# Layer 1 of two graph layers: aggregating rows of h2 over a split transposed adjacency, with packed loads and another order of work

**Trace summary.** One profiled execution on the slowest core, in us unless ns is written; L12 is line 12 of the kernel. 1 busy time (PEld: TensorE's weight loads), 2 busy tenths in 40 slices (PEclk: granted clock), 3 DMA queues, 4 the chain that ended last, 5 costly groups with the idle time before them and its releaser, 6 DMA issues.

```text
span 89.4 us, 1168 instructions; the slowest of 8 cores (85.8 to 89.4 us)
## 1 busy us (share of the span) xinstructions
PE 76.4 (85%) x417; PEld 66.5 (74%) x417; DVE 63.3 (71%) x151; ACT 30.8 (34%) x59; POOL 24.5 (27%) x26
## 2 busy tenths in 40 slices
PE   5929409999999947899999759999999999999970
PEld 5718307988988726699999457899988987889960
DVE  0012588583778999994689999999698876196480
ACT  5000202526594770630014818870004416023400
POOL 3000040009419997000009980000014000032600
PEclk9999965589999999555999999999999999999999
DMA  0789999997999994000000000000000000000436
GB/s 9 171 217 186 237 307 323 153 66 111 290 342 304 168 309 166 0 0 0 0 0 0 0 7 0 4 0 0 0 0 0 0 7 0 0 0 0 160 110 200
DMA packets 6397, 8.59 MB, mean 96 GB/s; under 512 B 364, under 2 KB 4088, under 8 KB 6392
## 3 DMA queue, kind: packets, MB, share of 16 engines
q1 hardware_dynamic: 6392, 8.53, 38.3%
HBM read 7.48 MB, written 1.05 MB: 95 GB/s over the span
## 4 chain that ended last, share of the span: by engine, by line
PE 38%; issue 27%; POOL 16%; DMA 8%; DVE 5%; SPq 2%; POOLq 0%
PE ps L619 35%; DMA x_in<-x 8%; POOL adj_in L233 7%; POOL x_in L224 5%; POOL rstd L221 4%; PE ps L626 2%; DVE xn L412 2%; DVE nmr L406 1%; DVE st L382 1%; DVE x L609 1%; SPq L188 1%; SPq L185 1%; SPq L184 0%; SPq L186 0%; PE ps L747 0%
## 5 line engine op out<-in xcount | busy, mean ns | idle before, releaser
L221 POOL TENSOR_TENSOR rstd<-ve,neg_half 128x4 f32<-128x4 f32 x4 | 4.6, 1138 | 42.5 <-DVE ve L395 42.5
L233 POOL TENSOR_TENSOR adj_in<-adj_in,mask_all 128x512 f32<-128x512 f32 x8 | 11.5, 1461 | 0.0
L619 PE MATMUL ps<-vh,Ph 128*128 128x258 f32 x32 | 10.0, 334 | 0.4 <-ACT Ph L296 0.4
L619 PE MATMUL ps<-vl,Ph 128*128 128x258 f32 x32 | 9.6, 323 | 0.0
L448 DVE TENSOR_TENSOR Pm<-E,adjT_in 128x512 f32<-128x512 f32 x8 | 8.4, 1080 | 0.7 <-ACT E L292 0.7
L619 PEld LDWEIGHTS ps<-vh,Ph 128*128 128x128 f32 x32 | 7.3, 228 | 0.9 <-ACT Ph L296 0.7
L452 DVE TENSOR_TENSOR Pl<-Pm,Ph 128x512 fp32r<-128x512 f32 x8 | 7.6, 963 | 0.3
L296 ACT ACTIVATE Ph<-Pm 128x512 fp32r<-128x512 f32 x8 | 5.0, 632 | 7.7 <-DVE Pm L448 7.6
L619 PEld LDWEIGHTS ps<-vl,Ph 128*128 128x128 f32 x32 | 7.5, 233 | 0.1
L619 PE MATMUL ps<-wqkT_sb 128*128 128x256 f32 x8 | 3.9, 641 | 3.5 <-DMA wqkT_sb<-wqkT 3.5
L238 POOL TENSOR_TENSOR x<-sv,x 128x256 f32<-128x256 f32 x4 | 2.9, 732 | 14.0 <-ACT sv L314 13.9
(11 more groups left out here) (135 smaller groups left out, 198.2 us busy)
## 6 DMA issues: line engine op xcount, KB each, us to landing
adjT_in<-adjT SPq DMA_DIRECT2D x2, 1024.0 KB, 16.1
adj_in<-adj SPq DMA_DIRECT2D x2, 1024.0 KB, 17.7
wqkT_sb<-wqkT SPq DMA_DIRECT2D x1, 512.0 KB, 9.2
x_in<-x SPq DMA_DIRECT2D x1, 512.0 KB, 10.8
mask_all<-nodemask SPq DMA_DIRECT2D x2, 256.0 KB, 16.2
out<-x SPq DMA_DIRECT2D x2, 256.0 KB, 2.7
out<-x SPq DMA_DIRECT2D x4, 128.0 KB, 2.1
wk_sb<-wk SPq DMA_DIRECT2D x1, 256.0 KB, 3.3
```

Source lines behind the costliest of these rows:

```text
L221: nc.gpsimd.tensor_tensor(rstd[:], ve[:], neg_half[:], ALU.pow).then_inc(rstd_sem, 1)
L233: nc.gpsimd.tensor_tensor(adj_t, adj_t, mask_all[n.number][:], ALU.mult).then_inc(adjm_ready, 1)
L619: mm = nc.tensor.matmul(out_ap, stationary, moving, start=begins and i == 0, stop=ends and i == len(pairs) - 1)
```

**Old kernel.**

- median of 3 runs: 89.99 us (89.27 to 90.08)
- profiled execution, span of its slowest core (its own time): 89.4 us
- spans of the 8 cores in it: 85.8 to 89.4 us
- TensorE busy: 76.4 us (85%)
- VectorE busy: 63.3 us (71%)
- ScalarE busy: 30.8 us (34%)
- GpSimd busy: 24.5 us (27%)
- moved by DMA: 8.59 MB

**Reference program.**

```python
h = relu(layernorm(x))
q, k, v = h @ Wq.T + bq, h @ Wk.T + bk, h @ Wv.T + bv
w = adj * exp(q @ k.T)
x = x + (w / sum(w, axis=2)) @ v
h = relu(layernorm(x))                        # h2
q, k = split(h @ Wqk, 2); v = h @ Wv1
agg = adj @ (k * mask)                        # bij,bjd->bid
w = mask * sum(q * agg, axis=-1) / sqrt(D)
x = x + softmax(w, axis=1)[:, :, None] * v
```

**Change tried.** The adjacency itself, the mask rows and the small weights' rows are no longer loaded. The host packs each input so that every partition reads one contiguous piece; x of the first graph is loaded first. Layer 1 computes agg = adj @ (h2 * mask) from the transposed adjacency, split into a high part (ScalarE) and a low part (GpSimd), and from rows of h2, split by VectorE. It multiplies agg by U = h2 M1 and sums over 256 columns in place of 512. M1 is formed later. The values of the second graph come ahead of the weighted values of the first, its scores behind them. ScalarE now normalises all rows of layer 1. Lines of the diff, cut:

```diff
-            sp.dma_start(wk_sb[:], wk.rearrange("(k p) d -> p k d", p=P)).then_inc(w0_landed, DMA)
-            sp.dma_start(rows_sb[:], rows).then_inc(rows_landed, DMA)
-            sp.dma_start(wq_bq[:, :, 0:D], wq.rearrange("(k p) d -> p k d", p=P)).then_inc(w0_landed, DMA)
             for part, tiles in enumerate(X_PARTS):
-                sp.dma_start(x_in[0][:, tiles], x_rows[0][:, tiles]).then_inc(x_landed[0][part], DMA)
...
+                sp.dma_start(x_in[0][:, tiles], x[0, :, tiles]).then_inc(x_landed[0][part], DMA)
+            sp.dma_start(w0_sb[:], w0).then_inc(w0_landed, DMA)
+            sp.dma_start(wvT_sb[:], wvT).then_inc(wv_landed, DMA)
+            sp.dma_start(x_in[1][:], x[1]).then_inc(x_landed[1][0], DMA)
+            sp.dma_start(adjT_in[0][:], adjT_dram[0]).then_inc(adjT_landed[0], DMA)
+            sp.dma_start(wqkT_sb[:], wqkT).then_inc(wqk_landed, DMA)
...
+            def adjacency_low(n, t):
+                pool.wait_ge(adjh_ready, n.count(T, t + 1))
+                nc.gpsimd.tensor_tensor(adjl[n.number][:, t], adjT_in[n.number][:, t], f32(adjh[n.number][:, t]),
+                                        ALU.subtract).then_inc(adjl_ready, 1)
...
+            pool.wait_ge(x1_ready, second.count(T, 1))
+            for t in range(T - 1):
+                adjacency_low(second, t)
             power(second, ve2, rstd2, var2, rstd2_ready)
+            adjacency_low(second, T - 1)
...
+            for t in range(T):
+                adjacency_high(first, t)
+            act.wait_ge(wv1_landed, DMA)
+            nc.scalar.activation(W1h[:], wv1_sb[:], ACT.Identity).then_inc(w1h_ready, 1)
+            for t in range(T):
+                adjacency_high(second, t)
+            act.wait_ge(pv_psum, T)
             exp_scores(second, 0)
+            normalise2(first, 0)
+            normalise2(first, 1)
             exp_scores(second, 1)
             P_high(second, 0)
-            h2T_high(first, 0)
-            h2T_high(first, 1)
+            normalise2(first, 2)
+            normalise2(first, 3)
             exp_scores(second, 2)
             P_high(second, 1)
             exp_scores(second, 3)
             P_high(second, 2)
+            h2T_high(first, 0)
+            h2T_high(first, 1)
             P_high(second, 3)
...
+            def split_rows(n, t):
+                dve.wait_ge(h2_ready, n.count(T, t + 1))
+                mask = mask_col[:, n.number, t:t + 1]
+                nc.vector.tensor_scalar(rows_h[:, t], h2[:, t], mask, None, ALU.mult).then_inc(rows_h_ready, 1)
+                dve.wait_ge(rows_h_ready, n.count(T, t + 1))
+                nc.vector.scalar_tensor_tensor(out=rows_l[:, t], in0=h2[:, t], scalar=mask, in1=f32(rows_h[:, t]),
+                                               op0=ALU.mult, op1=ALU.subtract).then_inc(rows_l_ready, 1)
...
+                nc.vector.tensor_tensor_reduce(out=w_products[:, t], in0=agg_tile(n, t), in1=U[n.number][:, t],
+                                               scale=mask_scaled[:, n.number, t:t + 1], scalar=0.0,
...
             neg_mean_rstd(second, mom2, rstd2, nmr2, rstd2_ready, nmr2_ready)
-            normalise2(second)
-            row_score(first, 1)
-            row_score(first, 2)
-            row_score(first, 3)
+            for t in range(T):
+                row_score(first, t)
+            for t in range(T):
+                split_rows(second, t)
             h2T_low(second, 0)
             h2T_low(second, 1)
...
+            def project_u(n, t):
+                accumulate(u_tile(n, t),
+                           [pair for q in range(KD) for pair in ((hh[:, q, rows_t], M1h[:, q]),
+                                                                 (hh[:, q, rows_t], M1l[:, q]),
+                                                                 (hl[:, q, rows_t], M1h[:, q]))]).then_inc(u_psum, 1)
+            def aggregate(n, t):
+                for j in range(T):
+                    if t == 0:
+                        pe.wait_ge(rows_l_ready, n.count(T, j + 1))
+                        pe.wait_ge(adjl_ready, n.count(T, j + 1))
+                    mm = accumulate(agg_tile(n, t), [(ah[:, j, rows_t], rows_h[:, j]), (ah[:, j, rows_t], rows_l[:, j]),
+                                                     (al[:, j, rows_t], rows_h[:, j])], begins=j == 0, ends=j == T - 1)
+                mm.then_inc(agg_psum, 1)
...
+            pe.wait_ge(w0_landed, DMA)
             for k in range(KD):
                 mm = accumulate(ps[:, BANK_M0 + k, 0:D + 1],
                                 [(wk_sb[:, q, k * P:(k + 1) * P], wq_bq[:, q]) for q in range(KD)])
             mm.then_inc(m0_psum, 1)
+            pe.wait_ge(const_ready, 3)
+            transposed(xn, BANK_TR[0], hT_psum, xn_ready(first))
...
+            for t in range(T):
+                scores(first, t)
+            pe.wait_ge(vl_ready, 2)
+            transposed(xn, BANK_TR[1], hT_psum, xn_ready(second))
+            project(second)
             pe.wait_ge(wqk_landed, DMA)
-            m1_block(0)
-            transpose_h(first)
-            m1_block(1).then_inc(m1_psum, 1)
...
+            for t in range(T):
+                values(second, t)
...
             for t in range(T):
                 weighted_values(first, t)
...
+            pe.wait_ge(x1_ready, T)
+            transposed(h2, BANK_TR2[0], h2T_psum, h2_rows_ready(first))
+            pe.wait_ge(h2Tl_ready, KD)
+            for t in range(T):
+                project_u(first, t)
+            pe.wait_ge(exp_ready, second.count(T, T))
             for t in range(T):
                 weighted_values(second, t)
...
+                aggregate(first, t)
+            pe.wait_ge(u_ready, 2)
+            transposed(h2, BANK_TR2[1], h2T_psum, h2_rows_ready(second))
+            pe.wait_ge(x1_ready, second.count(T, T))
+            aggregate(second, 0)
+            pe.wait_ge(h2Tl_ready, second.count(KD, KD))
+            log_weights_transposed(first)
+            aggregate(second, 1)
...
             values2(first, 1)
-            values2_beside(first, 2, lambda: log_weights_transposed(second))
-            values2(first, 3)
-            maxima_to_all(second)
+            values2(first, 2, lambda: log_weights_transposed(second))
+            values2(first, 3, lambda: maxima_to_all(second))
+            pe.wait_ge(u_ready, second.count(2, 2))
+            pe.wait_ge(w_ready, second.count(T, T))
             values2(second, 0)
             sum_to_all(second)
```

More of the change, by code:

```diff
@@ L41, in count, with graph_layers_kernel @@
         return self.number * per + k
-def graph_layers_kernel(nc, x, adj, adjT, nodemask, rows, wq, wk, wvT, bv, wqkT, wv1, out):
-    B, N, D = x.shape
-    T = N // P
+def graph_layers_kernel(nc, x, adjT_dram, w0, wvT, bv, wqkT, wv1, out):
+    B, _, T, D = x.shape
+    N = T * P
     KD = D // P
     VC = D + 2
-    ROWS = rows.shape[0]
-    BQ, BK, MASK = 0, KD, 2 * KD
     INV_SCALE = 1.0 / float(D) ** 0.5
[L52 to L58, removed]
+    W0_WK, W0_WQ = 0, KD * D
+    W0_BK = W0_WQ + KD * (D + 1)
+    W0_MASK = W0_BK + KD
+    assert T == 4 and KD == 2 and B == 2 and w0.shape[1] == W0_MASK + B * T
     first, second = Graph(0), Graph(1)
+    graphs = (first, second)
     with ExitStack() as ctx:
@@ L85, in small @@
[L85 to L97 removed]
+        BANK_WARM, BANK_M0, BANK_BIAS, BANK_M1 = 7, 0, 2, 0
@@ new lines, in graph_layers_kernel, with halves, u_tile @@
+        BANK_TR = ((4, 5), (0, 1))
+        BANK_SPROJ = ((6, 7), (2, 3))
+        BANK_V = ((0, 1, 2, 3), (4, 5, 6, 7))
+        BANK_S = (4, 5, 6, 7)
+        BANK_PV = ((1, 2, 3, 0), (4, 5, 6, 7))
+        BANK_TR2 = ((1, 2), (3, 0))
+        BANK_U = ((3, 0), (6, 7))
+        BANK_AGG = ((1, 2), (4, 5))
+        BANK_SMALL = (3, 0)
+        MAX_COL, SUM_COL = P, P + 8
+        def halves(bank):
+            return ps[:, bank, :].rearrange("p (k d) -> p k d", d=D)
+        def u_tile(n, t):
+            return halves(BANK_U[n.number][t // 2])[:, t % 2]
@@ new lines, in agg_tile, with v2_tile @@
+        def agg_tile(n, t):
+            return halves(BANK_AGG[n.number][t // 2])[:, t % 2]
+        def v2_tile(n, t):
+            if n is first:
+                return halves((1, 2)[t // 2])[:, t % 2]
+            return ps[:, (6, 7, 4, 5)[t], 0:D]
+        def small(n, col, width):
+            return ps[:, BANK_SMALL[n.number], col:col + width]
+        ident, ones, neg_half = sb("ident", [P, P]), sb("ones", [P, P]), sb("neg_half", [P, T])
+        w0_sb = sb("w0_sb", [P, W0_MASK + B * T])
@@ L202, in _ @@
[L202 to L213, removed]
@@ L217, in _ @@
+            sp.wait_ge(stored, 2 * T * DMA)
         @block.gpsimd
@@ L253, in _ @@
             add_value_bias(second)
-            mask_adjacency(first)
+            for t in range(T):
+                adjacency_low(first, t)
             power(first, ve2, rstd2, var2, rstd2_ready)
-            mask_adjacency(second)
+            pool.wait_ge(x1_ready, second.count(T, 1))
+            for t in range(T - 1):
```

(212 more changed lines are left out.)

356 lines of the change are left out of this document (146 added, 210 removed).

**Estimate beforehand.** TensorE was taken to bound the kernel from the first projection on; 90.0 - 5.3 (start) + 1.5 + 2 (added waits) = 88.2, less about 2 (credit), gave 86.2 us, between 82.5 and 89.8.

**Effect.** Change in run time: +16.2%.

The changed kernel takes 104.22 us (median of 4 runs, 103.69 to 104.32), against 89.7 us for the kernel before (median of 4). The ratio is 1.162, with a 95% interval of 1.154 to 1.170. The traced core has a span of 102.1 us. Times are about 2 us above spans in both kernels: the kernel before took 88.6 to 90.0 us in fourteen later runs, with spans of 86.8 to 88.2 us. Its execution shown ahead of the prediction, with a span of 89.4 us, is 1.2 us longer than the longest of these.

The account below looks back on a forecast made before the run.

Parts of the forecast that it names:

- The gain of the start: Before the first projection: with x landing first, the projection moves from 18.35 us to near 13, about 5.3 us gained.
- Idle time between 30 and 40 us I expect to stay: TensorE between 30 and 40 us: its 2.2 us idle stays, and the clock loss of 0.78 with it.
- The wait for the first graph's h2: Layer 1, first graph: transposes queue behind the second graph's exponentials and weighting; TensorE idles some 1.5 us more than 1.4.
- The wait of the second graph's aggregation: Layer 1, second graph: row splits on VectorE behind the first graph's row scores hold the aggregation back about 2 us.
- the case of a loss: Two chains of h2 each idle TensorE for 4 us and its clock falls: 92 us; chance of slower 0.16.
- The credit of 2 us: Whole kernel: about 2 us less for values moved into the gaps and a pipeline that waits less for GpSimd.
- TensorE's columns: Per graph, 24 score products of 512 columns become 48 aggregations of 256, 12 projections of 512 become 24 of 256: unchanged.
- the row sums: Row sums shrink to 256 of 512 columns, 747 ns before, and lie beside the path.

**Why the prediction was wrong.**

The prediction was 86.2 us, between 82.5 and 89.8: 90.0 us, less 5.3 for an earlier start, plus 1.5 and 2 for two added waits, less a credit of about 2. The kernel took 104.22 us, against 89.7 before.

The main cause of the outcome is the new order of work on the in-order engines, which leaves TensorE idle in three places, with half clock (1.2 GHz) after the gaps. With only queue positions moved (and separate row buffers for the two graphs), the same algebra took 92.09 us; with GpSimd's two additions of the value bias moved as well, 91.04. That is 13.2 of the 14.5 us of loss.

The gain of the start, put at 5.3 us, came out at 3.0 us on the traced cores and at 2.3 us between the medians of the eight cores (first projection at 16.45 us before, 14.1 after). The estimate set the new projection at 13 us against 18.35 us on the one traced core of before, which was the latest of its cores (14.6 to 18.35). On the traced core of the kernel after it came at 15.34 us: M0 waits 3.4 us for the packed weights and then takes 3.79 us at a clock of 0.50 (9 to 12 us), with the transposes behind it in the queue. And nothing was set against the gain for M1, which was only put off. Its eight products ran ahead of the first projection before (first two lines) and run behind the second graph's projection after (last line):

```profile
13.42 2.07 PE L619 MATMUL ps<-wqkT_sb 128*128 128x256 f32 x4 [3.52 <-DMA wqkT_sb<-wqkT]
...
16.99 1.81 PE L619 MATMUL ps<-wqkT_sb 128*128 128x256 f32 x4
...
38.78 1.89 PE L600 MATMUL ps<-wqkT_sb 128*128 128x256 f32 x8
```

The next product starts at 40.32 us, so M1 takes 1.5 us there, and of the 2.3 us about 0.8 is left.

"Idle time between 30 and 40 us I expect to stay" is the step that failed most. The change took away the work that filled this place. Before, half of the first graph's scores were held back until the second graph's rows were transposed, and ran while ScalarE and VectorE copied the transposed rows (hT) out of PSUM, from this line of the kernel before to 30.84 us:

```profile
27.95 0.48 PE L619 MATMUL ps<-hTh,sTh 128*128 128x512 f32 x1
```

Now all scores run first, and hT queues on ScalarE behind four exponentials, of which nothing needs the later ones before the second graph's values at 40.32 us. The idle time went from 1.8 and 0.4 us to 1.1 and 4.5 us. With queue positions moved in all three places the 4.5 us fell to 0.6.

The wait for the first graph's h2 (its rows normalised for layer 1), put at 1.5 us above the 1.4 of before, rose from 1.4 to 4.1 us in all, 2.7 more. The place and the mechanism (the queue behind exponentials and weighting, with no other work for TensorE) were right and the size was not. Here, too, the cover had moved: before, two score tiles of the second graph (53.11 to 55.99 us) ran between the transposes of h2 and the projection. Moving the first graph's h2 alone to earlier queue places gave back 4.1 us of time (100.12 us).

The wait of the second graph's aggregation, put at 2 us, was of that order: from the end of its transposes at 78.68 us to the second aggregation at 82.7, TensorE had 1.4 us of work (the twelve products of one aggregation at full clock), so 2.6 us went to waiting. Half clock behind it (products of 0.41 us in place of 0.28, from 83 to 86 us) comes on top. This place was not moved alone.

No term stood for a clock that falls in new gaps; that was named only for the case of a loss. On the traced core the two projections behind the gaps took 5.4 and 5.5 us where they need 3.0. With TensorE kept busy in the gaps by products that nobody reads, the kernel took 100.07 us, 4.2 us less, although no work of the kernel was moved. The granted clock was 0.50 behind the idle stretches and 1.00 when they were filled. The Trainium skill says in "TensorE: Matmul & The Clock Gate", section "What's actually happening": "the default state is throttled, and activity releases the throttle." The trace agrees, with these two numbers.

The credit of 2 us, for values moved into the gaps and for "a pipeline that waits less for GpSimd", had no row behind it. The second graph's values need the same hT that TensorE waits for, so they stand behind the first gap (40.32 us) and fill none of it. Waiting beside GpSimd cost time: nmr, the 4-column operation on which all of the second graph's normalisation hangs, took 2.35 us beside one of the value-bias additions, and 0.17 us without; moving both additions alone saved 4.7 us (99.55 us). The two ran at the same time, 22.00 to 24.35 us for nmr and 21.93 to 24.33 us for the addition. The Trainium skill has a rule on this in "SBUF — State Buffer", section "Who interferes with whom": a VectorE instruction with two inputs in SBUF contends with a GpSimd instruction that reads SBUF, and the port pair that they share is an exclusive lock. The trace agrees: nmr has two inputs in SBUF and ended 0.02 us behind the addition. The kernel before had these contacts too (0.62 us for the same nmr, 4.12 us for two weightings), but its held-back scores covered most of them.

The case of a loss that the prediction named, 92 us with two chains of h2 that idle TensorE for 4 us each and a falling clock, had the right kind of loss. Only the first graph's chain came near 4 us (3.9); the longest waits, 1.1 and 4.5 us in one place, were in layer 0, where the prediction saw no change.

What was right: TensorE's columns did not change (96 aggregations of 256 columns in the trace, 48 for each graph), the row sums are cheap (480 ns against 747), and the elementwise work that the new form adds is not most of the cost. With the low parts of the aggregation left out the kernel still took 102.33 us, and both long waits stayed (4.5 and 3.7 us).

**What to carry to other kernels.**

When a change reorders work on in-order engines, follow each producer that the busiest engine will wait for through its queue and add up what stands ahead of it; the busy share of that queue does not show it (VectorE was busy for 57% and ScalarE for 37% of the slow kernel, and TensorE waited for both). Count what the busiest engine still has to do meanwhile: work that looked like plain sequence in the old order may have been the cover for a chain. And price an idle gap on TensorE above its length: here filling the gaps with useless products returned 4.2 us. Work that an edit moves from ahead of the bottleneck's start to behind it is put off, not saved: take it off the gain, as the 1.5 us of M1 here.

**What the runs showed of the hardware that was not expected.**

An operation on four columns can take 2.35 us: its own work is 0.17 us, and the rest is GpSimd's addition, which began 0.07 us earlier. Delays of this kind do not show as idle time, since the waiting counts as busy: without them VectorE's busy time was 54.3 us in place of 58.1.

A gap of 1.9 to 2.0 us was enough to lower the clock on the traced cores (0.72 in the window behind it with all positions and the additions moved). Its length alone does not tell whether the clock falls. With only queue positions moved, all eight cores waited 1.9 us at that place; on three of them the clock fell (0.69 to 0.76 from 50 to 55 us), and on five it stayed at 1.00 from 15 to 85 us. These five took 74.2 to 74.4 us from the first projection to the end, and the three, whose clock had fallen once before as well, 75.8 to 76.2.
